# A four-stage graph network kernel: the node mixing of its last stage on two halves of the array

**Profile.** One profiled execution on the slowest core, in us unless ns is written; L12 is line 12 of the kernel. 1 busy time (PEld: TensorE's weight loads), 2 busy tenths in 40 slices (PEclk: granted clock), 3 DMA queues, 4 the chain that ended last, 5 costly groups with the idle time before them and its releaser, 6 DMA issues. The chain is left out here.

```text
span 1347.7 us, 27129 instructions
## 1 busy us (share of the span) xinstructions
PE 1252.2 (93%) x9076; PEld 996.1 (74%) x9076; DVE 1027.3 (76%) x2412; ACT 978.4 (73%) x1905; POOL 321.1 (24%) x618
## 2 busy tenths in 40 slices
PE   7999999999999999998768999999999697999997
PEld 6799889888988998897555777777777433555553
DVE  3778777867786786778448899999999477787875
ACT  5876677587658757774436889999899485677776
POOL 0111121111211211211013343434433200223232
PEclk9999999999999999999879999999999798999999
DMA  3000100100010000001000000000000000222221
GB/s 125 1 1 17 32 0 1 37 11 1 17 32 1 1 27 22 1 1 34 0 1 9 25 25 23 31 23 23 23 23 32 32 0 19 68 81 90 87 84 55
DMA packets 19997, 37.80 MB, mean 28 GB/s; under 512 B 3408, under 2 KB 5328, under 8 KB 19792
## 3 DMA queue, kind: packets, MB, share of 16 engines
q1 hardware_dynamic: 19920, 36.80, 8.3%
HBM read 20.01 MB, written 16.78 MB: 27 GB/s over the span
## 5 line engine op out<-in xcount | busy, mean ns | idle before, releaser
L838 ACT ACTIVATE early_scratch<-banks,consts 128x256 f32<-128x256 f32 (+2 forms) x624 | 310.2, 565 | 115.3 <-PE banks L409 106.8
L407 PE MATMUL banks<-early_rounded 128*128 128x256 f32 (+2 forms) x1040 | 344.8, 332 | 33.4 <-DVE early_rounded L1039 29.6
L408 PE MATMUL banks<-early_rounded 128*128 128x256 f32 (+2 forms) x1040 | 340.8, 328 | 0.0
L409 PE MATMUL banks<-early_rounded 128*128 128x256 f32 (+2 forms) x1040 | 340.6, 328 | 0.0
L407 PEld LDWEIGHTS banks<-early_rounded 128*128 128x128 f32 x1040 | 199.3, 192 | 52.5 <-issue 17.8
L409 PEld LDWEIGHTS banks<-early_rounded 128*128 128x128 f32 x1040 | 199.2, 192 | 13.2
L408 PEld LDWEIGHTS banks<-early_rounded 128*128 128x128 f32 x1040 | 199.3, 192 | 12.7
L694 POOL CAST early_rounded<-early_scratch 128x512 fp32r<-128x512 f32 (+2 forms) x160 | 89.8, 574 | 494.4 <-DVE early_scratch L1034 494.4
L794 ACT ACTIVATE attention_scratch<-banks 128x512 f32<-128x512 f32 x256 | 139.3, 604 | 32.5 <-PE banks L1455 18.8
L845 ACT ACTIVATE early_scratch<-early_scratch 128x512 f32<-128x512 f32 (+2 forms) x176 | 86.6, 518 | 54.7 <-DVE early_scratch L1025 44.6
L1034 DVE TENSOR_TENSOR early_scratch<-early_scratch 128x512 f32<-128x512 f32 (+2 forms) x176 | 92.2, 542 | 44.1 <-ACT early_scratch L845 40.0
(11 more groups left out here) (157 smaller groups left out, 2314.7 us busy)
## 6 DMA issues: line engine op xcount, KB each, us to landing
early_scratch<-in_x_dram SPq DMA_DIRECT2D x16, 512.0 KB, 3.6
x_away<-attention_scratch SPq DMA_DIRECT2D x32, 256.0 KB, 2.0
late_scratch<-x_away SPq DMA_DIRECT2D x32, 256.0 KB, 2.7
out_dram<-late_scratch SPq DMA_DIRECT2D x32, 256.0 KB, 2.0
x_all<-in_WihT_dram SPq DMA_DIRECT2D x1, 1024.0 KB, 8.5
x_all<-in_WhhT_dram SPq DMA_DIRECT2D x1, 768.0 KB, 9.9
wqkv<-in_Wqkv_dram SPq DMA_DIRECT2D x1, 192.0 KB, 6.9
kept_scratch<-in_W_dram SPq DMA_DIRECT2D x1, 192.0 KB, 2.5
```

Of the source, the lines that this page charges most:

```text
L407: pe.matmul(out, wt[0], mv[0], start=start, stop=False)
L408: pe.matmul(out, wt[1], mv[0], start=False, stop=False)
L409: return pe.matmul(out, wt[0], mv[1], start=False, stop=stop)
L838: nc.scalar.activation(gate_f[lane][gate][:, 0:cols], bank(bank_set("lstm", n, unit), gate)[:, 0:cols], ACT.Tanh if gate == G else ACT.Sig ...
```

**Starting point.**

| | us |
|---|---|
| time, median of 3 runs | 1343.89 (1343.46 to 1344.9) |
| time of the profiled execution | 1349.43 |
| span of the profiled execution | 1347.7 |
| TensorE busy in the span | 1252.2 (93%) |
| VectorE (DVE) busy | 1027.3 (76%) |
| ACT busy | 978.4 (73%) |
| POOL busy | 321.1 (24%) |

**Reference program.**

```python
x = _layernorm(x + _L0_gnn_ref(...))    # two graph convolutions, four short LSTMs
x = _layernorm(x + _L1_gnn_ref(...))    # attention with a mask
x = _layernorm(x + _L2_gnn_ref(...))    # two dense layers with batch norm
x = _layernorm(x + _L3_gnn_ref(x, W, adj, bias))

def _L3_gnn_ref(x, W, adj, bias):
    adj_0 = jnp.diag(jnp.diagonal(adj))
    adj_1 = jnp.triu(adj, k=1)
    adj_2 = jnp.tril(adj, k=-1)
    h = jnp.einsum('bjf,kfo->kbjo', x, W)
    out = jnp.einsum('ij,bjo->bio', adj_0, h[0]) + jnp.einsum('ij,bjo->bio', adj_1, h[1]) + jnp.einsum('ij,bjo->bio', adj_2, h[2])
    return out + bias[None, None, :]
```

**Modification.** Of the three node tables (diagonal, above it, below it), each 64-row half of the input nodes has blocks that are all zero. Each mix of 384 columns and 128 rows becomes two parts: "upper", from rows 0 to 63, with 256 columns, and "lower", from rows 64 to 127, with 256 columns, each in two matmul calls that accumulate into the same bank. PE's order alternates the upper part of one batch with the lower part of another. In the sums, the mixes become the stationary operand and the weights the moving one, so that the result is in node order, in twelve calls of 128 columns instead of three of 512. The transposes "back" and ACT's bias step are gone; POOL adds the bias, broadcast over rows, to x3_f beforehand, into four new buffers, and VectorE adds those to the sums from PSUM. The sums alternate between banks 1 and 6.

```diff
@@ -363,10 +363,11 @@
         mid.close()
 
 
-        f3 = Area(sb("late_scratch", 21 * GC))
+        f3 = Area(sb("late_scratch", 24 * GC))
         first_all = sb("first_all", B * P)
         mix_f = [f3.take(GB * 3 * P) for _ in range(2)]
-        z_f, oT_f = f3.take(GC), f3.take(GC)
+        z_f = f3.take(GC)
+        rest_f = [f3.take(GC) for _ in range(4)]
         y3 = [f3.take(GC) for _ in range(2)]
         y4 = [f3.take(GC) for _ in range(2)]
         x3_f = [f3.take(GC) for _ in range(4)]
@@ -577,6 +579,12 @@
             if isinstance(g, int):
                 return first_all[:, g * GC:(g + 1) * GC]
             return first_all[:, bass.ds(g * GC, GC)]
+
+        NB = P // 2
+
+        def every_other(ap, first):
+
+            return ap.rearrange("q (n t) -> q n t", t=NB)[:, first:first + 3:2, :]
 
         def batches_of(unit):
             return slice(unit * LB, (unit + 1) * LB)
@@ -709,8 +717,9 @@
             def mix_masks():
                 pool.wait_ge(late_weights_in, 16 * LATE)
                 for k, (comp, sign) in enumerate(((ALU.is_equal, 1), (ALU.is_gt, 1), (ALU.is_gt, -1))):
-                    nc.gpsimd.affine_select(out=raw2["adjk"][:, k * P:(k + 1) * P], in_=nadjT, compare_op=comp, fill=0.0,
-                                            base=0, pattern=[[-sign, P]], channel_multiplier=sign).then_inc(adjk_made, 1)
+                    nc.gpsimd.affine_select(out=raw2["adjk"][:, (2 - k) * P:(3 - k) * P], in_=nadjT, compare_op=comp,
+                                            fill=0.0, base=0, pattern=[[-sign, P]], channel_multiplier=sign)\
+                      .then_inc(adjk_made, 1)
 
 
 
@@ -779,13 +788,24 @@
                     nc.gpsimd.tensor_tensor(shift_cols[:, (place % 2) * GB:(place % 2) * GB + GB],
                                             mean[:, GB:2 * GB], rstd[:, GB:2 * GB], ALU.mult).then_inc(shift4, 1)
 
+            def add_bias(g, place):
+                pool.wait_ge(x3_kept, g + 1)
+                wait_if(pool, y4_made, g - 3)
+                nc.gpsimd.tensor_tensor(by_batch(rest_f[place], GB), by_batch(x3_f[place], GB),
+                                        out_bias.unsqueeze(1).broadcast_to([P, GB, P]), ALU.add).then_inc(biased, 1)
+
             for head in range(8):
                 do("rstds", 0, head, head % 4)
+                if head:
+                    add_bias(head - 1, (head - 1) % 4)
             with pool.Fori(2, GROUPS // 4) as i:
                 for at in range(4):
                     do("rstds", 0, i * 4 + at, at)
+                    add_bias(i * 4 + (at - 1), (at - 1) % 4)
             for head in range(GROUPS, GROUPS + 4):
                 do("rstds", 0, head, head % 4)
+                if head == GROUPS:
+                    add_bias(GROUPS - 1, (GROUPS - 1) % 4)
 
 
         @block.scalar
@@ -940,10 +960,6 @@
                     wait_if(act, w3_sums, g - 1)
                     at = part * 3 * P
                     copy(mix_f[place % 2][:, at:at + 3 * P], banks[:, 2 + part, 0:3 * P]).then_inc(mixes_kept, 1)
-                if what == "sums":
-                    act.wait_ge(w3_sums, g + 1)
-                    wait_if(act, o_turned, g)
-                    nc.scalar.activation(oT_f, banks[:, 1, :], ACT.Identity, bias=out_bias).then_inc(w3_kept, 1)
                 if what == "norm":
                     act.wait_ge(shift4, g + 5)
                     wait_if(act, out_stored[place % 2], (g - place % 2) * 8)
@@ -955,8 +971,8 @@
                                                    bias=shift_cols[:, at:at + 1], scale=rstd[:, GB + b:GB + b + 1])
                     ins.then_inc(out_ready, 1)
 
-            late_groups(act, [("norm", 0, 6), ("sums", 0, 4), ("scaled", 0, 0), ("mixed", 0, 3), ("mixed", 1, 3), ("mixed", 2, 3),
-                              ("mixed", 3, 3)], do)
+            late_groups(act, [("mixed", 2, 4), ("mixed", 3, 4), ("scaled", 0, 0), ("mixed", 0, 3), ("mixed", 1, 3),
+                              ("norm", 0, 6)], do)
 
 
         @block.vector
@@ -1241,9 +1257,11 @@
 
             def add_fourth(g, place):
                 st = late_cols(place % 2)[0]
-                dve.wait_ge(o_turned, g + 1)
+                dve.wait_ge(w3_sums, g + 1)
+                dve.wait_ge(biased, g + 1)
                 wait_if(dve, out_ready, g - 1)
-                nc.vector.tensor_tensor(y4[place % 2], banks[:, 6, :], x3_f[place], ALU.add).then_inc(y4_made, 1)
+                nc.vector.tensor_tensor(y4[place % 2], banks[:, (1, 6)[place % 2], :], rest_f[place], ALU.add)\
+                  .then_inc(y4_made, 1)
                 dve.wait_ge(y4_made, g + 1)
                 for b in range(GB):
                     ins = nc.vector.bn_stats(st[:, GB + b, :], y4[place % 2][:, b * P:(b + 1) * P])
@@ -1252,7 +1270,7 @@
             def norm_third(g, place):
                 _, _, _, mean, _, rstd = late_cols(place % 2)
                 dve.wait_ge(late_rstd, g + 1)
-                wait_if(dve, y4_made, g - 3)
+                wait_if(dve, biased, g - 3)
                 wait_if(dve, mixed, (g - 3) * GB)
                 for b in range(GB):
                     ins = nc.vector.tensor_scalar(x3_f[place][:, b * P:(b + 1) * P],
@@ -1508,28 +1526,33 @@
                     for b in range(GB):
                         ins = pe.transpose(banks[:, 0, b * P:(b + 1) * P], z_f[:, b * P:(b + 1) * P], ident)
                     ins.then_inc(z_turned, 1)
-                if what == "mix":
+                if what == "upper":
                     pe.wait_ge(x3_kept, g + 1)
                     wait_if(pe, mixes_kept, (g - 1) * GB + part + 1)
-                    pe.matmul(banks[:, 2 + part, 0:3 * P], x3_f[place][:, part * P:(part + 1) * P], raw2["adjk"],
-                              start=True, stop=True).then_inc(mixed, 1)
+                    mine = x3_f[place][0:NB, part * P:(part + 1) * P]
+                    out, table = banks[:, 2 + part, 0:3 * P], raw2["adjk"][0:NB, :]
+                    pe.matmul(out[:, 0:P], mine, table[:, 0:P], start=True, stop=False)
+                    pe.matmul(every_other(out, 2), mine, every_other(table, 2), start=False, stop=False)\
+                      .then_inc(upper_mixed, 1)
+                if what == "lower":
+                    pe.wait_ge(upper_mixed, g * GB + part + 1)
+                    mine = x3_f[place][NB:P, part * P:(part + 1) * P]
+                    out, table = banks[:, 2 + part, 0:3 * P], raw2["adjk"][NB:P, :]
+                    pe.matmul(every_other(out, 3), mine, every_other(table, 3), start=False, stop=False)
+                    pe.matmul(out[:, NB:NB + P], mine, table[:, NB:NB + P], start=False, stop=True).then_inc(mixed, 1)
                 if what == "sums":
-                    pe.wait_ge(mixes_kept, g * GB + GB)
-                    wait_if(pe, w3_kept, g)
-                    mixes = mix_f[place % 2].rearrange("q (b k t) -> q b k t", b=GB, k=3)
-                    for k in range(3):
-                        ins = pe.matmul(by_batch(banks[:, 1, :], GB), raw2["w3"][:, k * P:(k + 1) * P],
-                                        mixes[:, :, k, :], start=k == 0, stop=k == 2)
+                    wait_if(pe, y4_made, g - 1)
+                    for b in range(GB):
+                        pe.wait_ge(mixes_kept, g * GB + b + 1)
+                        mix = mix_f[place % 2][:, b * 3 * P:(b + 1) * 3 * P]
+                        for k in range(3):
+                            ins = pe.matmul(banks[:, (1, 6)[place % 2], b * P:(b + 1) * P],
+                                            mix[:, (2 - k) * P:(3 - k) * P],
+                                            raw2["w3"][:, k * P:(k + 1) * P], start=k == 0, stop=k == 2)
                     ins.then_inc(w3_sums, 1)
-                if what == "back":
-                    pe.wait_ge(w3_kept, g + 1)
-                    wait_if(pe, y4_made, g)
-                    for b in range(GB):
-                        ins = pe.transpose(banks[:, 6, b * P:(b + 1) * P], oT_f[:, b * P:(b + 1) * P], ident)
-                    ins.then_inc(o_turned, 1)
-
-            late_groups(pe, [("sums", 0, 4), ("mix", 0, 3), ("mix", 1, 3), ("mix", 2, 3), ("mix", 3, 3), ("back", 0, 4),
-                             ("turn", 0, 0)], do)
+
+            late_groups(pe, [("upper", 0, 3), ("lower", 2, 4), ("upper", 1, 3), ("lower", 3, 4), ("upper", 2, 3), ("lower", 0, 3),
+                             ("upper", 3, 3), ("lower", 1, 3), ("sums", 0, 4), ("turn", 0, 0)], do)
 
 
 # ---- launch: one core; the host lays the arrays out and gives the result its place
```

More of the change, by code:

```diff
@@ L278, in gnn_stack @@
         ident = c.take(P)
-        out_bias = c.take(1)
         lstm_bias = c.take(SKIPS * 4)
@@ L341, in gnn_stack @@
         w1_r = pair(kept_r, 2 * P)
-        assert kept_r.whole.shape[1] + 14 * P <= (LANES - 1) * 4 * LC
-        kept = Area(sb("kept_scratch", 14 * P + GROUPS * 18))
+        assert kept_r.whole.shape[1] + 15 * P <= (LANES - 1) * 4 * LC
```

(7 more changed lines are left out.)

**After the run.** New time over old: 0.997, so close to no change.

| | before | after |
|---|---|---|
| time, median | 1344.9 us (9 runs, 1343.46 to 1347.93) | 1340.99 us (9 runs, 1338.91 to 1343.54) |
| ratio, 95% interval | | 0.997 (0.9958 to 0.9981) |
| span of the profiled execution | 1347.7 us | 1340.3 us |

The kernel became 3.9 us faster, 0.3%. The forecast was 1322 us (1309 to 1338), 23 us less.

A forecast was written before the change was run, and what follows sets the result against it. TensorE was taken to bound the last stage: about 4.6 us of work plus hand-over losses, 5.35 us a round instead of 6.04; 32 rounds save 32 x 0.69 = 22 us, giving 1322 us, range 1309 to 1338 us.

The forecast's parts named there:

- The bound and the parts: Last stage: TensorE is the bound at 6.04 us a round, about 4.6 us after the change; VectorE next at 4.9 us.
- The overlap of the halves: Mixes of the last stage: both array halves run at once, 256 columns each instead of 384, four mixes in 1.7 us.
- the small row tiles of the attention stage: Sign for overlap at L1441: 32 records in 1.10 us, where the pace of L1420 would need 3.24 us.
- The rival of the forecast: Mixes: halves don't overlap, 512 columns in turn, 3.4 us; round 6.4 us, kernel about 1356 us; chance of slower 0.10.
- the loss at hand-overs: TensorE's round: bank wait and gaps of short products behind waits lift about 4.6 us to 5.35 us, by estimate.
- the wait for the bank: Upper product of part 2 waits for ACT's copy of the same bank, one pair of products between; no size of its own.
- eight full-array records directly ahead of a block on other tiles: Sign at L1471: 0.99 us where L1420 takes 0.81, taken as short products behind waits leaving gaps.
- the pace of short products: Sums: twelve products of 128 columns need about 2.45 us, as L1420's eight records take 0.81 us with weight loads hidden.

**Why the prediction was wrong.**

**The bound and the parts.** The forecast had TensorE as the only bound of the last stage, 6.04 us a round, VectorE next at 4.9 us. That was right: after the change VectorE still idles 29.2 us in 160 us waiting for the sums, and when TensorE no longer had to wait for a PSUM bank, the round fell at once from 6.0 to 5.38 us.

**The overlap of the halves.** The forecast had the two 64-row halves of the array stream at the same time. It read this off the small row tiles of the attention stage, and it was right. Upper and lower records start together, and within each half they are 0.11 us apart. The rival of the forecast, halves that stream in turn and a round of 6.4 us, did not occur. The Trainium skill, TensorEngine Tiling (Array Packing), Key Properties, says that different tiles can load weights and multiply in parallel; the trace agrees, with starts 0.01 to 0.02 us apart.

**The step that failed: the loss at hand-overs.** TensorE's work was put at 4.6 us a round and, by an estimate, 0.75 us were added for hand-overs, 5.35 us in all. The measured round is 6.0 us, so the loss was 1.4 us: this term was set at half its size. The runs split it:

- 0.6 us is the wait for the bank: the upper product of the third batch writes the PSUM bank from which ACT still copies a finished mix. The forecast named it, and gave it no time of its own. ACT begins its copy 0.43 us after the last record of the lower product starts, the copy takes 0.49 us, the next product starts 0.15 us later: 1.07 us, and TensorE's order puts one pair of half-array products, about 0.44 us, in between. This is the main cause of the measured outcome. With two alternating banks for each of the two late mixes, and nothing else of the mixing changed, the kernel took 1323.2 us against 1341.0 us, and the round 5.38 us against 6.0 us.
- About 0.5 us is one visit to the half array in each round, from products on all 128 rows to products on 64 and back, a cost that the forecast did not have at all. With TensorE's order changed so that the sums stand between two stretches of half-array products, a second visit in each round, and next to no wait of TensorE, the round was 5.87 us against 5.38 us in the kernel with alternating banks. The kernel with all of the change but the split, its mixes left on the full array, gives the same price: its round is 5.70 us, the halves stream 0.82 us less (2.58 us against 16 records of 0.11 us, 1.76 us), and yet the round with them falls by 0.32 us only. It shows as longer first records (0.2 us instead of 0.11 us), a lag at the end of the stretch, and 0.1 us more on the sums and on the transposes next to it; with full-array mixes the same sums take 2.69 us and not 2.78 us. The Trainium skill, TensorEngine Tiling (Array Packing), Key Properties, states that changing the tiling mode drains the engine; the records fit that, though no run shows the drain apart from the rest of a visit, 0.49 us there and back. The profile before had signs of it: 32 records on four 32-row tiles of the attention stage, eight to a tile, took 1.10 us, where 8 x 0.11 = 0.88 us would be their stream, and eight full-array records directly ahead of a block on other tiles took 0.99 us. The forecast put the latter down to waits, and no run here takes it apart.
- About 0.2 us is the pace of short products, 128 columns each. Twelve products of 128 columns were put at 2.45 us, by eight records in 0.81 us of the attention stage; without any half-array neighbour they take 2.69 us, 0.11 us a record, the pace that the transposes of the kernel before already had (four in 0.44 us). That they wait for four separate copies is no part of it: in the kernel with alternating banks, one wait for all left the round at 5.38 us. Why the eight records of the attention stage came closer together stays open.

**The net of the parts.** Dropping the transposes and making the mixes the stationary operand of the sums brings 0.33 us a round; alone, with the mixes left on the full array, this took the kernel to 1331.5 us. The halves save 0.82 us of streaming and give back 0.6 us for the bank and 0.5 us for the visit, so the whole change, at 1341.0 us, ends 9.5 us behind this part of it alone. Of the 3.9 us left, at most 0.8 us are steady rounds; the rest is a shorter fill and drain of the pipeline. Why these are shorter was not taken apart.

**The range.** The kernel with two alternating banks comes out at 1323.2 us, next to the forecast of 1322 us. That does not save the forecast, it is luck: the allowance of 0.75 us was made for the bank wait and for gaps behind waits, and happens to be as large as the visit and the pace together.

**What to carry to other kernels.**

Where a faster product writes a bank again, add up the release chain (end of the product, start of the copy, the copy, start of the next product) and compare it with the work that stands between in the engine's order: here 1.07 us against 0.44 us ate most of the gain. A visit to the split array costs about half a microsecond here, so compare the saving in columns with the number of visits. With no bank to wait for and one visit a round, the split was worth its price (1323.2 us against 1331.5 us with full-array mixes); with two visits it was not (1338.2 us). So group all half-array products of a round. When a bank is freed for one use by giving up alternation elsewhere, look for the ring that this closes: one bank for the sums did no harm with the sums behind all the mixes, but with the sums between the two stretches of mixes the kernel took 1374.3 us with one bank for them (and two more for the mixes), and 1338.2 us with two, 36 us less.

**What the runs showed of the hardware that was not expected.**

- One visit to 64-row halves and back costs TensorE 0.49 us beyond the stream of its products (5.38 to 5.87 us a round).
- Float32 records of 128 columns follow one another every 0.11 us, at the full granted clock (1.00 in the windows from 1180 to 1300 us), on the whole array and on its halves, weight loads included; two halves keep this pace side by side.
- Semaphore waits between short products that are already fulfilled cost nothing measurable: four or one ahead of 24 records, 5.38 us a round both times.
